# Smaller routing groups in a six-stage decoder kernel: 3, 3, 2 and 5, 3 tiles instead of 4, 4 and 4, 4, with the rows fetched in pieces of 2, 5 and the rest

## The chip, the core and the metric

One core of one Trainium2 chip (trn2) runs the whole kernel in one launch. The metric is device time in microseconds (us). TensorE (PE in the profile) multiplies matrices, VectorE (DVE) and ScalarE (ACT) work on elements, GpSimd (POOL) here does small norms and issues the indirect DMAs, SyncE (SP) issues all other DMAs. Each engine runs its own instructions strictly in the order in which they were written.

## The reference

Eight sequences ("tiles") of 128 tokens with 128 channels, float32, pass six residual stages, each with a layer norm ahead of it:

```
x = x + L0_attn(norm(x))    # 16 heads of 8, causal softmax, low-rank corrections   (SOFT)
x = x + L0_xattn(norm(x))   # linear attention on ctx, running sums over keys       (LINEAR)
x = x + L0_ffn(norm(x))     # 8 experts, hidden 256, the best 2 of each token       (K3)
x = x + L1_attn(norm(x))    # linear attention, 16 heads of 64, gated               (WIDE)
x = x + L1_xattn(norm(x))   # softmax attention on ctx                              (CROSS)
x = x + L1_ffn(norm(x))     # 8 experts, hidden 512, the best 1 of each token       (K6)
```

The two expert stages are the only ones in which tiles meet: tokens of several tiles are sorted by expert, so that one block of 128 rows needs one expert's weights.

## The kernel before

**Lanes and side stream.** Every engine's program is merged from four streams by `in_turn` (line 129), which reads a string of digits, `ORDER[engine]` (lines 50 to 83): a digit 0, 1 or 2 emits the next step of that attention lane, a 3 the next step of the side stream with the expert groups. A step is what stands between two `yield`s. On TensorE a SOFT or CROSS tile has 13 steps (xT, q, k, v, s01, s23, nmT, st01, st23, yq, yb, yT, o), a LINEAR tile 11 (the same without s01, s23 and nmT, and with z), a gate 2 (xT, logits), a WIDE tile 19 (xT, 8 projections, 8 products of states and outputs, 2 for the last projection), an expert group 1 and 3 more per block. Lane 0 takes tiles 0, 3, 6 through the first layer and then 1, 4, 7 through the second, lane 1 takes 1, 4, 7 and then 2, 5, lane 2 takes 2, 5 and then 0, 3, 6 (lines 93 and 94).

**An expert group.** `GROUPS3` and `GROUPS6` (lines 84 and 85) say which tiles are routed together; a group of n tiles is sorted into `blocks_of` = 8 + (slots - 8) // 128 blocks, where slots = 128 n times the experts per token (line 144): 15 blocks for each first-layer group (K3), 11 for each second-layer group (K6), 52 in all. A group does the following, in this order:

- VectorE waits for the logits of the group's last tile (`wait_logits`) and computes the sorting in 18 (K6) or 28 (K3) tiny operations (`dve_route3`, `dve_route6`, `dve_slots`), with one TensorE step in between (`pe_ranks`, line 1143).
- GpSimd scatters each tile's normalized rows to HBM (line 455, two per tile in K3, one in K6).
- SyncE waits for the block offsets, loads the weights of the first three blocks into a ring of three (line 401), waits for the scatters and fetches the sorted rows back in three pieces of 5 blocks (line 410, `PART`, `PARTS`).
- Per block: TensorE transposes the rows (line 1157), ScalarE copies them, TensorE multiplies up (line 1169 or 1199), ScalarE and VectorE make the hidden values, TensorE multiplies down (line 1177 or 1211), ScalarE copies the block out (line 946), SyncE stores it and loads the weights of the block three further on (lines 414 and 416).
- When all blocks are stored, GpSimd gathers each tile's rows (line 466; in K6 also a bias row, line 471), and VectorE adds them to the residual (lines 752 and 756, or 777 and 780). After K6 SyncE stores the tile (line 420).

A WIDE tile starts only when its residual is complete (`wait_row`, line 327: `acc_ready`); so tile t of the second layer waits for the whole first-layer group that holds t.

**Start.** GpSimd clears `xb_in` (line 491), and SyncE waits for that (line 391), clears every group's rows in HBM from it (line 393) and then loads the second layer's weights w4 and w5 (line 395).

Of the kernel before, what the change touches and what calls it, by code (L numbers as in the profile page):

```python
# [35 lines left out]
LAYOUT = {  # L36
    "x": [("x", B * D)],
    "consts": [("ident", 128), ("causal", T), ("causal_t", T), ("lower_t", T), ("neg_half", 1),
               ("q_lo", 1), ("k_lo", 1), ("rank8", 8), ("iota", 16), ("steps", 8), ("one8", 8)],
    "w1": [("wqk", 2 * NG * 128), ("wv", D), ("wo", D), ("bqk", 2 * NG), ("bv", D), ("bo", D)],  # L40
    "ctx": [("ctx_t", B * T)],
    "w2": [("wqk", 2 * NG * 128), ("wv", D), ("wq", D), ("wo", D), ("bqk", 2 * NG), ("bv", D), ("bq", D),
# [6 lines left out]

ORDER = {  # L50
    "pool": (
        "3301202100221010203333331332011013333201333313333333032102213332303313302213333001203333333320333302"
        "3333333313"
    ),
    "dve": (
        "0001132212000000023200002022311111122122020211200011010000003000022110002200211112003222000220212020"
        "2022110221112120010010211001121102020202011222211110022220200102211222122000000000001110011001210111"
        "0121002200220030333333330313322232312323200300302323200222022010113021032111212121110012103001101313"
        "1103000210330000030300310031131001113130300033111101331111131313331131311313331113113131113311111113"
        "3221233010120122120002020001323013333231333031333330333330203330230020001022010211020202202212112222"  # L60
        "0100022132123111000103101110011311311100300320221233112122332232302021303101031113130311121233122232"
        "3322322112332210121212223321332233223222322222222222223300033122221200001220000321321220020100103301"
        "0101000000001110020211012221112111110010001221231303330300200111303222333313332231122302011111202010"
        "1021122002010232000000201023102002002022000020110200001032221200003222222002100022022000203001332323"
        "00222000332033220333333333333333333333333333333330"
    ),
    "act": (
        "0010221201000002201120200101201120212201221021010102212001002022010010002201221200211112012202201022"
        "1001200111031000021300330133333330313033131331033333333311311331313333313113331133133331122020020102"
        "0020200200122312120012112100111112023133132300303033013313330221322332333330323331132113312331323233"  # L70
        "3222312332332232233322222000100000010021201221210101112110002112200120010212220222320333013102311303"
        "100003300003301332203033230223110303333323322230020002020333233333333333333333330333333"
    ),
    "pe": (
        "0010012120212000201020120021201000121210122010012022120011002002002220101212101202102102022010120200"
        "2101212102020101001202112010212203010010202220210102112000012010101031233133133033030031031033103133"
        "1013033131333133131331313131333131133133333331111112122000220011020020123002020012212021010020212211"
        "0201012110122101230131310330310332013233011302332031233231331323023132331312332123121332310332321322"
        "3123233232232322322222220200201021010002002001120102010101021121201012001210110312022021011012022021"
        "0212323020132330103013302130313002030300103031023303220200033120323223010320332303303232303202020120"  # L80
        "20020203333332333330333333333333333333333333"
    ),
}
# [12 lines left out]

SHARED = {
# [51 lines left out]
def build(nc, ins, out):  # L149
    ctx = ExitStack()  # L150
    with ctx:
# [3 lines left out]
        def sem(name):  # L155
            return ctx.enter_context(nc.semaphore(name))
# [37 lines left out]
        lanes = []  # L194
        for i in range(LANES):
            lane = {}
# [37 lines left out]
        def visits(i):  # L234


            made, count = [], {key: 0 for key in SHARED}
            for stage, t in [(stage, t) for t in FRONT[i] for stage in (SOFT, LINEAR, GATE3)] + \
                    [(stage, t) for t in BACK[i] for stage in (WIDE, CROSS, GATE6)]:
                kind = stage["kind"]  # L240
                tiles = (BACK if any(stage is q for q in (WIDE, CROSS, GATE6)) else FRONT)[i]
                made.append(lanes[i] | stage | dict(stage=stage, t=t, lane=i, first=t == tiles[0], count=dict(count)))
# [20 lines left out]
        paths = [visits(i) for i in range(LANES)]  # L263

        xb_in = sb("xb_in", [128, BLOCKS_MAX, D])
        rows_in = [sem(f"rows_in_{i}") for i in range(PARTS)]
        xbT = sb("xbT", [128, 2, 128])
        w_ring = sb("w_ring", [128, WRING, 2 * HID6 + C6])
        w_in = [sem(f"w_in_{i}") for i in range(WRING)]
# [113 lines left out]
        @block.sync  # L383
        def _(sp):
            sp.dma_start(loaded["consts"][:], ins["consts"]).then_inc(load["consts"], 16)
            sp.dma_start(lora_in[:], ins["lora"]).then_inc(load["lora"], 16)
            for name in ("x", "w1", "ctx", "w2"):
                sp.dma_start(loaded[name][:], ins[name]).then_inc(load[name], 16)
            sp.dma_start(mask_in[:], ins["mask"]).then_inc(load["mask"], 16)
            sp.dma_start(loaded["gates"][:], ins["gates"]).then_inc(load["gates"], 16)  # L390
            sp.wait_ge(prepared, 1)
            for f, g in groups:
                sp.dma_start(g["xs"].rearrange("(b p) d -> p b d", p=128), xb_in[:, 0:g["nb"], :]).then_inc(zeroed, 16)
            for name in ("w4", "w5"):
                sp.dma_start(loaded[name][:], ins[name]).then_inc(load[name], 16)

            def weights(f, g, b):
                m = g["m"] + b
                row = sp.value_load(g["offset"][0:1, b:b + 1], min_val=0, max_val=7 * 128)
                name, n = ("w3", 3 * HID3) if f is F3 else ("w6", 2 * HID6 + C6)  # L400
                sp.dma_start(w_ring[:, m % WRING, 0:n], ins[name][bass.ds(row, 128), :]).then_inc(w_in[m % WRING], 16)

            for f, g in groups:
                sp.wait_ge(f["route"], g["base"] + f["offset_at"])
                for b in range(WRING):
                    weights(f, g, b)
# [914 lines left out]
def over_rows(v):  # L1321
    return np.broadcast_to(v[None, :], (128, v.shape[0]))


def lay_out(a):
# [10 lines left out]
            "iota": over_rows(np.arange(16)), "steps": over_rows(128 * np.arange(8)), "one8": np.ones((128, 8)),  # L1336
        },
        "ctx": {"ctx_t": a["ctx_1024"].transpose(2, 0, 1).reshape(D, B * T)},
    }
# [47 lines left out]
```

## Time and profile before

| | |
|---|---|
| three runs | 628.13, 632.40, 633.19 us, median 632.4 us |
| the profiled execution: own time | 629.7 us |
| its span, first to last instruction | 627.9 us |
| busy share of the span | PE 78%, PEld (weight loads) 60%, DVE 58%, ACT 37%, POOL 20% |
| mean granted TensorE clock | 0.864 of full speed |
| DMA | 45.81 MB, mean 73 GB/s |

1.8 us lie outside the span. A stretch's row of the windows view gives the busy time of each engine, the number of its instructions and the granted clock; busy time multiplied by the granted clock is called "full-clock work" below, since a stretch with many stalls is also granted less clock, and its instructions then take longer for the same work.

### The profile page before, as it was taken

To read this page: it belongs to the slowest core of one execution; us is meant where nothing else is said; L and a number is where in the kernel's file an instruction comes from. 1 tells how busy PE (TensorE), PEld (TensorE's weight loads), DVE (VectorE), ACT (ScalarE), POOL (GpSimd) and SP (SyncE) were. 2 spreads that over 40 slices of the span, in tenths; PEclk is the share of its full clock that TensorE was granted. 3 is DMA by queue.
4 is the path that set the end of the run, shared out by engine and by line. 5 is a ranking of instruction groups with operands and counts; after the bars stand their busy time and mean duration, and the time that the engine had idled before them with its cause. 6 is when DMAs were issued, how large, how long until landed. Compare 5 with 4: busy or idle time off the path is not lost.

```text
span 627.9 us, 10650 instructions
## 1 busy us (share of the span) xinstructions
PE 489.2 (78%) x3904; PEld 375.4 (60%) x3904; DVE 365.4 (58%) x1065; ACT 232.7 (37%) x662; POOL 125.3 (20%) x235
## 2 busy tenths in 40 slices
PE   3897689887778888599989988698979999515660
PEld 1655566656547766456767666566748797314550
DVE  2665685675866555689756665787673766221111
ACT  1325422334244335144535344355254553301220
POOL 5100211102420100345201011701221020520004
PEclk9969866777787789799989999899698999757995
DMA  9900000000005234100133331100051332133441
GB/s 298 367 20 3 1 1 2 1 1 1 27 21 156 95 114 120 28 17 27 48 104 112 112 98 46 31 1 2 1 162 40 103 94 81 46 127 93 148 122 50
DMA packets 32884, 45.81 MB, mean 73 GB/s; under 512 B 3232, under 2 KB 24352, under 8 KB 32704
## 3 DMA queue, kind: packets, MB, share of 16 engines
q1 hardware_dynamic: 31040, 41.46, 21.4%
q0 software_dynamic: 1792, 3.67, 2.1%
q8 instruction: 31, 0.51, 0.4%
q14 instruction: 21, 0.17, 0.1%
HBM read 36.21 MB, written 8.91 MB: 72 GB/s over the span
## 4 chain that ended last, share of the span: by engine, by line
PE 49%; DVE 19%; DMA 11%; ACT 7%; issue 6%; POOL 6%; SPq 2%; POOLq 0%; DVEq 0%; ACTq 0%
PE PS L1169 4%; PE PS L1040 4%; PE PS L1243 4%; DMA w_ring<-in_w_dram 4%; PE PS L1199 3%; PE PS L1110 3%; PE PS L1044 3%; PE PS L1066 3%; DMA xb_in<-f_xs 2%; PE PS L1085 2%; DVE lane_qks L521 2%; PE PS L1061 2%; PE PS L1240 2%; DVE lane_xn L513 2%; PE PS L1280 2%
## 5 line engine op out<-in xcount | busy, mean ns | idle before, releaser
L426 POOL TENSOR_TENSOR lane_ve<-lane_mv,lane_eps 128x1 f32<-128x1 f32 x48 | 10.9, 227 | 341.9 <-DVE lane_mv L509 341.9
L907 ACT ACTIVATE lane_qk<-PS,in_w 128x128 f32<-128x128 f32 x192 | 54.7, 377 | 31.6 <-PE PS L1040 25.6
L546 DVE TENSOR_REDUCE lane_mx<-PS 128x4 f32<-128x512 f32 x64 | 41.8, 684 | 23.9 <-PE PS L1066 23.6
L1243 PE MATMUL PS<-in_w,lane_xT 128*128 128x512 f32 x96 | 48.2, 609 | 3.2 <-DVE lane_p L805 3.1
L466 POOL DMA_INDIRECT y_in<-f_ys,f_slot x24 | 23.2, 967 | 115.5 <-DMA f_ys<-y_out_sb 110.0
L914 ACT ACTIVATE lane_p<-PS 128x512 f32<-128x512 f32 x64 | 35.6, 600 | 27.6 <-PE PS L1085 27.5
L770 DVE TENSOR_SCALAR hidden<-PS,w_ring 128x128 f32<-128x128 f32 x44 | 12.3, 354 | 48.9 <-PE PS L1199 48.9
L1169 PE MATMUL PS<-xbT,w_ring 128*128 128x128 f32 x240 | 36.2, 297 | 4.2 <-ACT xbT L938 2.2
L1157 PE MATMUL PS<-in_consts,xb_in 128*128 128x128 f32 x52 | 16.3, 314 | 25.8 <-DMA xb_in<-f_xs 20.1
L521 DVE SCALAR_TENSOR_TENSOR lane_qks<-lane_hi_v,in_consts,lane_qk 128x512 fp32r<-128x512 f32 x48 | 35.8, 746 | 0.8
L1110 PE MATMUL PS<-lane_p,lane_v 128*32 128x128 f32 x768 | 35.0, 340 | 1.5 <-ACT lane_p L914 1.4
L1169 PEld LDWEIGHTS PS<-xbT,w_ring 128*128 128x128 f32 x240 | 31.5, 204 | 7.0 <-issue 4.2
L1040 PE MATMUL PS<-lane_xT,in_w 128*128 128x128 f32 x192 | 33.1, 327 | 2.1 <-ACT lane_xT L895 2.0
L1199 PE MATMUL PS<-xbT,w_ring 128*128 128x128 f32 x176 | 27.9, 308 | 8.2 <-DMA w_ring<-in_w_dram 5.9
L895 ACT ACTIVATE lane_xT<-PS 128x128 f32<-128x128 f32 x48 | 13.2, 281 | 55.3 <-PE PS L1024 55.1
L926 ACT ACTIVATE lane_nm_yq<-PS 128x512 f32<-128x512 f32 x24 | 14.3, 596 | 50.5 <-PE PS L1110 49.3
L513 DVE TENSOR_SCALAR lane_xn<-in_x,lane_mv,lane_rs 128x128 f32<-128x128 f32 x32 | 22.6, 710 | 17.3 <-POOL lane_rs L428 17.1
L1040 PEld LDWEIGHTS PS<-lane_xT,in_w 128*128 128x128 f32 x192 | 29.1, 232 | 4.4 <-ACT lane_xT L895 2.5
L938 ACT ACTIVATE xbT<-PS 128x128 f32<-128x128 f32 x52 | 14.5, 279 | 46.4 <-PE PS L1157 46.1
L1199 PEld LDWEIGHTS PS<-xbT,w_ring 128*128 128x128 f32 x176 | 24.4, 214 | 11.9 <-DMA w_ring<-in_w_dram 7.6
L455 POOL DMA_INDIRECT f_xs<-xn_all,f_slot x24 | 24.1, 1005 | 31.8 <-DVE f_slot L672 15.3
L1110 PEld LDWEIGHTS PS<-lane_p,lane_v 128*32 128x32 f32 x768 | 25.8, 136 | 6.5 <-ACT lane_p L914 2.5
(171 smaller groups left out, 1137.3 us busy)
## 6 DMA issues: line engine op xcount, KB each, us to landing
w_ring<-in_w_dram SPq DMA_DIRECT2D x30, 384.0 KB, 3.1
w_ring<-in_w_dram SPq DMA_DIRECT2D x22, 514.0 KB, 3.6
f_ys<-y_out_sb SPq DMA_DIRECT2D x52, 64.0 KB, 1.5
xb_in<-f_xs SPq DMA_DIRECT2D x10, 320.0 KB, 6.2
in_w<-in_w_dram SPq DMA_DIRECT2D x1, 3072.0 KB, 13.5
f_xs<-xb_in SPq DMA_DIRECT2D x2, 960.0 KB, 9.2
in_w<-in_w_dram SPq DMA_DIRECT2D x2, 772.0 KB, 10.3
f_xs<-xb_in SPq DMA_DIRECT2D x2, 704.0 KB, 7.2
```

The lines of the kernel that those rows point to most:

```text
L455: e.indirect_dma_start(g["xs"], bass.IndirectOffsetOnAxis(ap=g["slot"][:, c, j:j + 1], axis=0), xn_all[:, t, :], None).then_inc(f["scatter ...
L466: e.indirect_dma_start(y_in[:, gather % GRING, c, :], None, g["ys"], bass.IndirectOffsetOnAxis(ap=g["slot"][:, c, j:j + 1], axis=0)).then_ ...
L513: e.tensor_scalar(xn, X[:, t, :], s["mv"][:, 0:1], s["rs"], ALU.subtract, ALU.mult).then_inc(up(s, "xn_ready"), 1)
L521: e.scalar_tensor_tensor(s["qks"][:, a:a + NG, :], s["hi"][:, a:a + NG, :], const["k_lo"] if a else const["q_lo"], s["qk"][:, a:a + NG, :] ...
L546: e.tensor_reduce(s["mx"][:, i, :], PS[:, (b1, b0)[i % 2], :].rearrange("p (g k) -> p g k", g=NG), AX.X, ALU.max).then_inc(up(s, "max_read ...
L907: last = e.activation(s["qk"][:, a + g, :], PS[:, bank, g * T:(g + 1) * T], ACT.Identity, bias=s["w"]["bqk"][:, a + g:a + g + 1])
L914: e.activation(s["p"][:, i].rearrange("p g q -> p (g q)"), PS[:, (b1, b0)[i % 2], :], ACT.Exp, scale=float(HD) ** -0.5).then_inc(up(s, "p_ ...
L1040: last = e.matmul(PS[:, b1, g * T:(g + 1) * T], s["wqk"][:, g, :], s["xT"], start=True, stop=True)
L1110: last = e.matmul(PS[QUAD * g:QUAD * (g + 1), b1, i * T:(i + 1) * T], s["v"][:, NG * i + g, :], s["p"][:, i, g, :], start=True, stop=True)
L1169: last = e.matmul(PS[:, bank_of(m), at:at + T], w[:, at:at + 128], xbT[:, m % 2, :], start=True, stop=True)
L1199: last = e.matmul(PS[:, bank_of(m), at:at + T], w[:, at:at + 128], xbT[:, m % 2, :], start=True, stop=True)
L1243: last = e.matmul(PS[:, bank, :], s["xT"], w[:, u % 2 * HALF4:(u % 2 + 1) * HALF4], start=True, stop=True)
```

## The change

The first-layer tiles are routed in groups of 3, 3 and 2 (13, 13 and 11 blocks), the second-layer tiles in groups of 5 and 3 (12 and 10 blocks): 59 blocks instead of 52, five groups instead of four. A group's rows are fetched in pieces of 2 blocks, 5 blocks and the remaining ones (`CUTS`). All four order strings are new. In GpSimd's string the clearing of `xb_in` moves behind the first LINEAR norm. Which lane takes which tile stays as it was; `PATHS` only writes it differently.

```
-GROUPS3 = ((0, 1, 2, 3), (4, 5, 6, 7))
-GROUPS6 = ((0, 1, 2, 3), (4, 5, 6, 7))
-BLOCKS_MAX = 15
-PART = 5
-PARTS = 3
+GROUPS3 = ((0, 1, 2), (3, 4, 5), (6, 7))
+GROUPS6 = ((0, 1, 2, 3, 4), (5, 6, 7))
+BLOCKS_MAX = 18
+CUTS = (0, 2, 7)
...
-FRONT = ((0, 3, 6), (1, 4, 7), (2, 5))
-BACK = ((1, 4, 7), (2, 5), (0, 3, 6))
+PATHS = ((("front", 0), ("front", 3), ("front", 6), ("back", 1), ("back", 4), ("back", 7)),
+         (("front", 1), ("front", 4), ("front", 7), ("back", 2), ("back", 5)),
+         (("front", 2), ("front", 5), ("back", 0), ("back", 3), ("back", 6)))
...
+        def parts_of(g):
+
+            ends = [*CUTS[1:], BLOCKS_MAX]
+            return [(a, min(b, g["nb"])) for a, b in zip(CUTS, ends) if a < g["nb"]]
...
-                for i in range(PARTS):
-                    a, b = i * PART, min((i + 1) * PART, g["nb"])
+                for i, (a, b) in enumerate(parts_of(g)):
                     sp.dma_start(xb_in[:, a:b, :], g["xs"].rearrange("(b p) d -> p b d", p=128)[:, a:b, :]).then_inc(rows_in[i], 16)
...
-            if b % PART == 0:
-                e.wait_ge(rows_in[b // PART], 16 * (g["k"] + 1))
+            if b in CUTS:
+                i = CUTS.index(b)
+                e.wait_ge(rows_in[i], 16 * len([q for _, q in groups[:g["k"] + 1] if len(parts_of(q)) > i]))
...
+    "pe": (
+        "0020102122001100120202102010210201202021121120210201011000200102100120212120201102201202202100101121"
+        "0302010122120210201201320130312012332012301330113033230033330133012330213213313020233203210130320331"
+        "3013030013313131300100100201221301022121220212102202210102110200023232300103303213323022031013031203"
+        "3230133231302303233003123312303320312331301332021303130131101011011121201210121203020212021021122020"
+        "0220100231033202203303123203123020303132332313302032330230123230231033032133012303301300120111100111"
+        "3010202112001122001002200221120223033233200321312322003233030213323210230320320332132332303231303132"
+        "303230321303321010210101010111133313333323330333333333333333333333"
+    ),
```

In the new TensorE string, counted by the steps above: the first block of the first group stands right behind step yq of SOFT tile 4; the last down-product of the first group stands behind step v of SOFT tile 7; the last down-product of the 5-tile group (K6) stands behind step st23 of CROSS tile 7 and step s01 of CROSS tile 5, whose s23 is two steps later; step st23 of that tile stands behind step yT of CROSS tile 7. In the new VectorE string the first two residual additions of the 5-tile group stand ahead of step inv of CROSS tile 7.

## Rows read from the trace of the kernel before

**Rows 1.** The page: busy time, share of the span, instructions of each engine.
```profile
PE 489.2 (78%) x3904; PEld 375.4 (60%) x3904; DVE 365.4 (58%) x1065; ACT 232.7 (37%) x662; POOL 125.3 (20%) x235
```

**Rows 2.** The page: shares of the chain that ended last.
```profile
PE 49%; DVE 19%; DMA 11%; ACT 7%; issue 6%; POOL 6%; SPq 2%; POOLq 0%; DVEq 0%; ACTq 0%
```

**Rows 3.** TensorE's timeline: start, us, engine, line, operation, [idle before].
```profile
148.75 1.94 PE L1110 MATMUL PS<-lane_p,lane_v 128*32 128x128 f32 x32 [0.18 <-ACT lane_p L914]
...
195.41 0.27 PE L1157 MATMUL PS<-in_consts,xb_in 128*128 128x128 f32 x1
...
196.15 0.29 PE L1132 MATMUL PS<-in_gates,lane_xT 128*128 128x8 f32 x2
...
220.30 0.39 PE L1132 MATMUL PS<-in_gates,lane_xT 128*128 128x8 f32 x2 [0.96 <-ACT lane_xT L895]
...
253.88 0.71 PE L1177 MATMUL PS<-w_ring,hidden 128*128 128x128 f32 x4 [0.94 <-DVE hidden L747]
...
265.55 0.33 PE L1024 MATMUL PS<-in_consts,lane_xn 128*128 128x128 f32 x1 [1.47 <-DVE lane_xn L513]
...
370.26 0.29 PE L1132 MATMUL PS<-in_gates,lane_xT 128*128 128x8 f32 x2
...
399.52 0.27 PE L1024 MATMUL PS<-in_consts,lane_xn 128*128 128x128 f32 x1
```

**Rows 4.** Windows: stretch, length, busy (x) of PE PEld DVE ACT POOL; PEclk, DMA, GB/s.
```profile
155.00:222.00 67.00, 53.35 (x442) 43.04 (x441) 46.62 (x134) 26.73 (x85) 14.86 (x24) 0.80 0.25 76
195.00:222.00 27.00, 22.74 (x183) 19.78 (x184) 18.84 (x54) 11.55 (x37) 3.10 (x8) 0.87 0.29 89
222.00:265.60 43.60, 32.93 (x270) 25.50 (x268) 23.06 (x59) 15.37 (x47) 6.76 (x11) 0.88 0.30 85
265.60:533.00 267.40, 240.35 (x1933) 184.53 (x1933) 184.53 (x535) 119.31 (x320) 55.33 (x98) 0.96 0.21 63
319.00:387.00 68.00, 63.47 (x563) 50.77 (x563) 40.87 (x115) 31.69 (x92) 5.91 (x14) 0.97 0.29 86
533.00:553.20 20.20, 10.91 (x114) 7.44 (x112) 6.52 (x31) 5.62 (x13) 9.14 (x12) 0.74 0.16 44
568.30:610.50 42.20, 29.44 (x187) 25.04 (x187) 6.76 (x24) 11.10 (x42) 0.00 (x0) 0.90 0.41 119
```

**Rows 5.** Groups by line: busy us, mean ns of one.
```profile
L1169 PE MATMUL PS<-xbT,w_ring 128*128 128x128 f32 x240 | 36.2, 297 | 4.2 <-ACT xbT L938 2.2 <-DMA w_ring<-in_w_dram 1.8
L1177 PE MATMUL PS<-w_ring,hidden 128*128 128x128 f32 x120 | 19.8, 290 | 1.1 <-DVE hidden L747 0.9
L1157 PE MATMUL PS<-in_consts,xb_in 128*128 128x128 f32 x52 | 16.3, 314 | 25.8 <-DMA xb_in<-f_xs 20.1 <-ACT y_out_sb L946 5.4
```

**Rows 6.** The chain that ended last, in order of time, from 531 us on.
```profile
531.77 1.16 PE PS L1211 x8
...
543.73 0.29 DVE in_x L777
...
558.79 0.97 POOL f_xs L455
...
560.06 4.96 DMA f_xs<-xn_all,f_slot
565.03 3.16 DMA xb_in<-f_xs
...
617.37 0.30 DVE in_x L777
...
624.62 0.30 DVE in_x L777
```

**Rows 7.** DMA issues: count, KB each, median us from issue to landing.
```profile
xb_in<-f_xs SPq DMA_DIRECT2D x10, 320.0 KB, 6.2
...
xb_in<-f_xs SPq DMA_DIRECT2D x2, 64.0 KB, 4.7
```

**Rows 8.** GpSimd's timeline at the second LINEAR norm.
```profile
64.70 0.19 POOL L426 TENSOR_TENSOR lane_ve<-lane_mv,lane_eps 128x1 f32<-128x1 f32 x1 [17.23 <-DVE lane_mv L509]
```

More of the change, by code:

```diff
@@ L38 @@
     "consts": [("ident", 128), ("causal", T), ("causal_t", T), ("lower_t", T), ("neg_half", 1),
-               ("q_lo", 1), ("k_lo", 1), ("rank8", 8), ("iota", 16), ("steps", 8), ("one8", 8)],
+               ("q_lo", 1), ("k_lo", 1), ("rank8", 8), ("iota", 20), ("steps", 8), ("one8", 8)],
     "w1": [("wqk", 2 * NG * 128), ("wv", D), ("wo", D), ("bqk", 2 * NG), ("bv", D), ("bo", D)],
@@ L51 @@
     "pool": (
-        "3301202100221010203333331332011013333201333313333333032102213332303313302213333001203333333320333302"
-        "3333333313"
+        "0210321002123103333332010210133333320333033312011233333320013333201213333002333332012333333330323133"
+        "3333310333"
     ),
     "dve": (
-        "0001132212000000023200002022311111122122020211200011010000003000022110002200211112003222000220212020"
-        "2022110221112120010010211001121102020202011222211110022220200102211222122000000000001110011001210111"
@@ L58 @@
[L58 to L62, printed above, removed]
@@ L63 @@
-        "0101000000001110020211012221112111110010001221231303330300200111303222333313332231122302011111202010"
-        "1021122002010232000000201023102002002022000020110200001032221200003222222002100022022000203001332323"
-        "00222000332033220333333333333333333333333333333330"
+        "0002231123100000002220000110111322122221222101011100003322020020200201100011100100022202222210211202"
+        "0101101120010121011221010002021002212000012110222122113120031323230323030333302211313131323233311203"
@@ new lines @@
+        "2031010120301000001000032202320211203031031101332022002202322121312311311002010130312013201103000212"
+        "3110312332232232100113300010133111302003000030300110101010031133032231103211330313333300333320232330"
+        "2333023322023101221313120122002220220220021031222112013110111323012213001233100000100202332003030222"
+        "2312312002203203111133003030011332002311032000223130121133331111102011101331102121130131231313103131"
+        "3233220303303323201232112301330032333020020121320311322221022023221212200103330010320201102002030030"
@@ L66 @@
+        "1232232233022220302230323030010302323100000030123112233123311100100101113310131032130302323330133332"
+        "3303103201022121000301231231221010111220011210022013222022000002022022022302222000113101222222220220"
+        "223000300001002211011122232111111330033300001133230331111133333333133333333333203333333333"
     ),
     "act": (
-        "0010221201000002201120200101201120212201221021010102212001002022010010002201221200211112012202201022"
-        "1001200111031000021300330133333330313033131331033333333311311331313333313113331133133331122020020102"
@@ L70 @@
-        "0020200200122312120012112100111112023133132300303033013313330221322332333330323331132113312331323233"
-        "3222312332332232233322222000100000010021201221210101112110002112200120010212220222320333013102311303"
-        "100003300003301332203033230223110303333323322230020002020333233333333333333333330333333"
+        "0021022110000020222012110120000121221221201011100002121200210022001101000002222213121101330312233012"
+        "2321330231311301303333333331233003020330213303331303030310030311330021122013122122012220220101010101"
@@ L73 @@
+        "2231300030303233323302133303333132023332023330213333233133331320103030113013110111120121220220102210"
+        "2202321000000303322333223013320133131333303321203322302332133333300300331023011110111020021112100120"
+        "0220202002232233013322310033332323200133330322332323231133332003303302011011101130333133333333333333"
+        "332333333"
     ),
     "pe": (
-        "0010012120212000201020120021201000121210122010012022120011002002002220101212101202102102022010120200"
-        "2101212102020101001202112010212203010010202220210102112000012010101031233133133033030031031033103133"
@@ L77 @@
[L77 to L81, printed above, removed]
-    ),
-}
@@ L237, in visits @@
             made, count = [], {key: 0 for key in SHARED}
-            for stage, t in [(stage, t) for t in FRONT[i] for stage in (SOFT, LINEAR, GATE3)] + \
-                    [(stage, t) for t in BACK[i] for stage in (WIDE, CROSS, GATE6)]:
+            stages = {"front": (SOFT, LINEAR, GATE3), "back": (WIDE, CROSS, GATE6)}
+            for stage, t in [(stage, t) for half, t in PATHS[i] for stage in stages[half]]:
                 kind = stage["kind"]
-                tiles = (BACK if any(stage is q for q in (WIDE, CROSS, GATE6)) else FRONT)[i]
-                made.append(lanes[i] | stage | dict(stage=stage, t=t, lane=i, first=t == tiles[0], count=dict(count)))
+                first = not any(s["stage"] is stage for s in made)
+                made.append(lanes[i] | stage | dict(stage=stage, t=t, lane=i, first=first, count=dict(count)))
                 for key, kinds in SHARED.items():
@@ L265, in build @@
         xb_in = sb("xb_in", [128, BLOCKS_MAX, D])
-        rows_in = [sem(f"rows_in_{i}") for i in range(PARTS)]
+        rows_in = [sem(f"rows_in_{i}") for i in range(len(CUTS))]
         xbT = sb("xbT", [128, 2, 128])
@@ L1335, in lay_out @@
             "k_lo": np.where(in_quadrant == 2, -1.0, 0.0), "rank8": over_rows(np.arange(8, 0, -1)),
-            "iota": over_rows(np.arange(16)), "steps": over_rows(128 * np.arange(8)), "one8": np.ones((128, 8)),
+            "iota": over_rows(np.arange(20)), "steps": over_rows(128 * np.arange(8)), "one8": np.ones((128, 8)),
         },
```

## The prediction

> **What bounds the kernel now.** I read the page's busy times first: TensorE is busy for 78% of the span, VectorE for 58% [rows 1]; nothing is full over the whole. The chain that ended last is 49% TensorE, 19% VectorE, 11% DMA [rows 2]: work on several engines in turn. So I read stretches. Full-clock work (busy time by granted clock) per us says how well a stretch is packed [rows 4]. From 155 to 222 us it is 53.35 x 0.80 / 67 = 0.64, in the part from 195 on, where blocks run too, 22.74 x 0.87 / 27 = 0.73; from 222 to 265.6 us 0.66; from 265.6 to 533 us 240.35 x 0.96 / 267.4 = 0.86; from 319 to 387 us, where two or three lanes and a group run at once, 0.905, the best. Then comes a tail of one group alone: routing from 553.2 us, blocks from 568.3 to 610.5 us, end at 627.9 us.
>
> The poor stretches have a cause in TensorE's timeline [rows 3]. Lane 2 has its last first-layer logits at 196.15 us and lane 0 at 220.30 us, but the first WIDE tile starts at 265.55 us, after the first group of 15 blocks (195.41 to 254.6 us, 3.95 us each): lane 2 stands still for 69 us, lane 0 for 45 us. The second group does the same on a smaller scale: lane 0 is ready at 370.26 us and starts its next tile at 399.52 us.
>
> **The change, part by part.** *More work.* A first-layer block costs TensorE 36.2 / 30 + 19.8 / 30 + 16.3 / 52 = 2.18 us busy [rows 5], about 2.0 at full clock, since its stretches were granted 0.87 to 0.97 [rows 4]. Seven more make 14.0. The second layer has 22 blocks as before, but one moves out of the tail (12 and 10): by the tail's row 29.44 x 0.90 / 11 = 2.4 [rows 4]. Ahead of the last routing TensorE so gets 16.4 us more. VectorE gets a fifth group's routing (some 28 operations of about 0.19 us, an estimate) and two operations per block, some 11 us in all; it idles for 83 us between 265.6 and 533 us, which hides it, and costs up to 11 us if just these places are full. ScalarE's copies and tanh and 2.7 MB more of weights are hidden likewise: 120 of 267 us busy, DMA share 0.21 [rows 4].
>
> *An earlier start.* In the new order the first block stands behind step yq of SOFT tile 4, which ended at 148.75 + 1.94 = 150.7 us [rows 3]. All that the lanes do ahead of it is the same in both kernels. So I start the account at 150.7 us instead of 195.4 us.
>
> *The account.* Before, the work from 150.7 us to the last routing was 2.7 (up to 155 us, at 0.64) + 42.7 + 29.0 + 230.7 + 8.1 = 313.2 us of full-clock work [rows 4]; now 313.2 + 16.4 = 329.6. First part, up to the last block of the first group, which now stands behind step v of SOFT tile 7 (about 220 us before): 2.7 + 42.7, and 13 blocks where 27 / 3.95 = 6.8 ran, so 6.2 x 2.0 = 12.4 more: 57.8. Last part, after the 5-tile group: about 10. Between them 329.6 - 57.8 - 10 = 261.8.
>
> Two rates have to be chosen. The first part mixes three lanes with blocks, which the trace shows only with two lanes or fewer (0.73, the lower end); with other stages it shows 0.905 (the upper end). I take 0.80, nearer the row of the same stages: 57.8 / 0.80 = 72.3, so 223.0 us. For the middle the ends are 0.863, what the trace has with its idle lanes, and 0.905; the lanes now wait less, so I take 0.875: 261.8 / 0.875 = 299.2, so 522.2 us.
>
> *The last hand-over gets worse.* Before, 20.2 us lie between the first second-layer group's last block and the next routing [rows 4]. The first addition of its rows came at 543.73 us, 10.8 us after that block's end at 532.9 us [rows 6]: copy, store, GpSimd's gathers. In the new VectorE order CROSS tile 7's inv is queued behind that addition, TensorE's yT behind inv, and CROSS tile 5's st23 behind yT. So st23 comes some 12 us after the last block. From the addition to the routing 553.2 - 543.73 = 9.5 us passed before; st23, yq, yb and inv, which then came ahead of it, are some 5.5 us more (an estimate): 27 us in all, to 549.2 us. Bounds: 20, if tile 5 is not late, and 32.
>
> *The tail gets shorter.* One scatter less is 560.06 - 558.79 = 1.27 us [rows 6]; one block less 42.2 / 11 = 3.84 us [rows 4], paced by the weight loads, which don't change; one tile's gathers less (624.62 - 617.37) / 3 = 2.42 us [rows 6]. A first piece of 2 blocks: pieces of 320 KB land after 6.2 us, of 64 KB after 4.7 us [rows 7]; a 128 KB piece lies between, so it gains 0 to 1.1 us, of which I take 0.6; the 3.16 us of the last fetch [rows 6] is the ceiling. Its later pieces are issued right behind it, and blocks take 3.84 us each, so they are in time. Together 8.1 of 627.9 - 553.2 = 74.7 us, leaving 66.6 us. Ahead of the tail the smaller piece is inside the rates.
>
> The Trainium skill (DMA: Bandwidth & Descriptors, Rules for kernel authors) advises large transfers and says that small ones pay mostly overhead; by it the small piece would gain nothing and the sum be 0.6 us higher, which the rows of 64 KB and 320 KB, not proportional to size, half bear out.
>
> *The clearing of xb_in, later.* GpSimd has 17.23 us of idle time at that place [rows 8], which hides some 2 us of memset; the transfers that follow fall where the first lanes use no DMA. I cost it at nothing; without the cover it is 2 us. The transfers no longer meet the first loads, for which I allow up to 1 us of gain.
>
> *Sum.* 549.2 + 66.6 = 615.8 us of span, 617.6 us with the 1.8 us around it. The profiled execution (629.7 us) was faster than the median of the runs (632.4 us) by a factor of 1.0043; so 620 us for a median.
>
> **The rivals.** *A, denser.* Removing the idle lanes could pack the whole way as the best stretch, 0.905: 319.6 / 0.905 = 353.1, so 503.8 + 27 + 66.6 = 597.4 us, 602 us as a median. For it: weight loads were busy only 50.77 of 68 us in that stretch against 63.47 for the matmuls [rows 4], so TensorE was not at its end. Against it: the first-layer stages had VectorE busy for 46.62 of 67 us, and where they ran beside blocks they reached 0.73.
> The Trainium skill (Perfetto Trace Analysis, Identifying the Most-Contended Engine) holds that matmul busy time is a poor measure of TensorE's headroom and weight-load busy time a better one; by it the trace speaks for A.
>
> *B, the extra blocks eat it.* The lanes' own latency, not their idle neighbours, limits packing; then the old rates stay, 0.733 and 0.863: 57.8 / 0.733 + 261.8 / 0.863 = 78.9 + 303.4, so 533.0 + 27 + 66.6 = 626.6 us, 631 us as a median: no change. For it: from 155 to 222 us the packing was 0.64 with most lanes at work [rows 4]. Against it: the 69 and 45 us.
>
> *C, slower: one hand-over more lies bare.* Between a group's last product (ends at 254.6 us) and the WIDE step that waits for it (265.55 us) pass 11 us of store, gather, addition and norm [rows 3]. The first layer now has three, and behind the third (tiles 6, 7) both lanes 0 and 2 wait, with lane 1's tile 5 alone to cover; GpSimd, waiting for the stored rows, has their next norms queued behind its gathers. If tile 5 has run out or is late itself, so that less than 11 us of its work is left, up to 11 us come on top of B: 637.6 us, 642 us as a median. Against it: by the order seven WIDE projections and the end of tile 4 stand in that gap.
>
> That the groups would not shrink can be left out: the block counts follow from line 144.
>
> **How the numbers follow.** Forecast 0.46, A 0.18, B 0.21, C 0.15. The forecast's own spread, with the hand-over from 20 to 32 us and the middle rate from 0.863 to 0.89, is about 610 to 630 us. I give 602 to 640 us: A down to its value and B inside, C and the far side of A left out. A measurement of this kernel can tell about 1% from no change, so from 626 to 639 us is "the same". Faster: A and nearly all of the forecast, 0.63; the same: B and the forecast's edge, 0.23; slower: C, 0.14.
>
> **What would show it right or wrong.** The first block of the first group near 150 us, its last near 223 us, the first WIDE tile near 234 us (265.6 before); full-clock work per us near 0.80 up to there and 0.875 from there to the 5-tile group's last block near 522 us; the last routing near 549 us and 66.6 us from it to the end. A rate under 0.73 in the first part, a middle rate at or under 0.863, or a wait of over 5 us at the first WIDE tiles of any group would make the forecast wrong; a tail over 70 us would make the part that I hold for surest wrong.

## The result, and the profile after

The changed kernel takes 614.73 us (median of four runs, 610.52 to 615.33) beside 630.26 us for the kernel before, measured with it: ratio 0.968, interval 0.959 to 0.977. A second set of runs on another occasion gave 611.78 us beside 632.39 us, ratio 0.976, interval 0.969 to 0.982. (The ratios leave disturbed runs out, and the first counts two more runs of 605.29 and 610.96 us, so they are not the quotients of the medians.) So it is 2 to 3% faster; forecast were 620 us and a range of 602 to 640 us. The profiled execution took 610.52 us with a span of 608.6 us, forecast 615.8 us.

The page of the kernel after, busy times (beside [rows 1]) and, behind the dots, the shares of the chain that ended last (beside [rows 2]):

```profile
PE 485.2 (80%) x3968; PEld 378.5 (62%) x3996; DVE 370.8 (61%) x1107; ACT 236.1 (39%) x684; POOL 125.9 (21%) x236
...
PE 38%; DVE 15%; DMA 9%; POOL 7%; issue 6%; ACT 4%; SPq 1%; POOLq 0%; DVEq 0%; ACTq 0%
```

Seven more blocks, and TensorE is busy for 4 us less (by the count of weight loads 28 matmul records are missing, under 1%). TensorE's timeline after, at the places that the prediction named (before: [rows 3]):

```profile
155.95 0.48 PE L1164 MATMUL PS<-in_consts,xb_in 128*128 128x128 f32 x1
...
217.70 0.71 PE L1184 MATMUL PS<-w_ring,hidden 128*128 128x128 f32 x4
...
232.09 0.45 PE L1126 MATMUL PS<-in_consts,lane_y 128*128 128x128 f32 x1 [2.34 <-DVE lane_y L609]
232.60 0.48 PE L1030 MATMUL PS<-in_consts,lane_xn 128*128 128x128 f32 x1
...
337.48 0.47 PE L1030 MATMUL PS<-in_consts,lane_xn 128*128 128x128 f32 x1 [5.09 <-DVE lane_xn L519]
...
346.54 0.30 PE L1030 MATMUL PS<-in_consts,lane_xn 128*128 128x128 f32 x1
...
517.82 1.39 PE L1218 MATMUL PS<-w_ring,hidden 128*128 128x128 f32 x11
...
542.98 0.21 PE L1149 MATMUL PS<-f_pad,lower_tb 128*128 128x32 bf16 x1 [1.68 <-DVE f_expert L738]
...
556.58 0.45 PE L1164 MATMUL PS<-in_consts,xb_in 128*128 128x128 f32 x1 [13.31 <-DMA xb_in<-f_xs]
```

The first block starts at 155.95 us, the first group ends at about 218.2 us, the first WIDE tile starts at 232.60 us (265.55 before), the 5-tile group ends at 519 us, the last routing stands at 542.98 us. Windows of the same kernel between these points (columns as in [rows 4]):

```profile
156.00:218.20 62.20, 55.39 (x494) 48.06 (x492) 46.14 (x134) 31.68 (x108) 9.46 (x23) 0.94 0.24 76
218.20:519.00 300.80, 268.83 (x2266) 209.19 (x2282) 212.98 (x637) 135.27 (x376) 64.86 (x114) 0.96 0.25 76
...
519.00:543.00 24.00, 12.14 (x122) 8.68 (x124) 9.70 (x40) 5.41 (x13) 11.09 (x14) 0.71 0.17 47
556.50:593.60 37.10, 26.26 (x170) 22.36 (x170) 5.63 (x20) 10.52 (x39) 0.00 (x0) 0.91 0.41 127
```

Full-clock work per us is 55.39 x 0.94 / 62.2 = 0.837 in the first part and 268.83 x 0.96 / 300.8 = 0.858 in the middle.

Of the 19.3 us that the span fell, the way from the end of step yq of SOFT tile 4 to the last routing gave 402.5 - 387.1 = 15.4 and the tail 74.7 - 65.6 = 9.1; the start took 5.2 back (150.7 to 155.9 us).

### The profile page after: what moved, and what is told of

It reads as the page before. It is cut to its first block, busy times and chain, and to the rows that moved or that the text cites. A ratio compares the mean times of both kernels' runs of the same rounds, so it can differ in the third digit from the quotient of the medians.

```text
span 608.6 us, 10947 instructions
## 1 busy us (share of the span) xinstructions
PE 485.2 (80%) x3968; PEld 378.5 (62%) x3996; DVE 370.8 (61%) x1107; ACT 236.1 (39%) x684; POOL 125.9 (21%) x236
## 3 DMA queue, kind: packets, MB, share of 16 engines
q1 hardware_dynamic: 34912, 45.59, 23.8%
## 4 chain that ended last, share of the span: by engine, by line
PE 38%; DVE 15%; DMA 9%; POOL 7%; issue 6%; ACT 4%; SPq 1%; POOLq 0%; DVEq 0%; ACTq 0%
PE PS L1176 5%; DMA w_ring<-in_w_dram 4%; PE PS L1250 3%; PE PS L1206 3%; POOL y_in L472 3%; PE PS L1287 2%; PE PS L1091 2%; DVE lane_mx L552 2%; PE PS L1116 2%; PE PS L1218 2%; DMA y_in<-in_b_dram,f_expert 2%; PE PS L1046 2%; PE PS L1247 2%; POOL lane_rs L434 2%; PE PS L1086 2%
## 5 line engine op out<-in xcount | busy, mean ns | idle before, releaser
L432 POOL TENSOR_TENSOR lane_ve<-lane_mv,lane_eps 128x1 f32<-128x1 f32 x48 | 11.3, 235 | 354.8 <-DVE lane_mv L515 354.8
L1176 PE MATMUL PS<-xbT,w_ring 128*128 128x128 f32 x296 | 43.1, 291 | 1.7 <-ACT xbT L944 1.4
L1176 PEld LDWEIGHTS PS<-xbT,w_ring 128*128 128x128 f32 x296 | 37.5, 199 | 4.7 <-issue 2.9
L1164 PE MATMUL PS<-in_consts,xb_in 128*128 128x128 f32 x59 | 18.7, 316 | 21.3 <-DMA xb_in<-f_xs 16.6
L1116 PE MATMUL PS<-lane_p,lane_v 128*32 128x128 f32 x768 | 32.7, 328 | 2.1 <-ACT lane_p L920 2.1
L519 DVE TENSOR_SCALAR lane_xn<-in_x,lane_mv,lane_rs 128x128 f32<-128x128 f32 x32 | 25.8, 806 | 13.5 <-POOL lane_rs L434 13.3
L944 ACT ACTIVATE xbT<-PS 128x128 f32<-128x128 f32 x59 | 16.4, 278 | 43.8 <-PE PS L1164 43.5
L1206 PE MATMUL PS<-xbT,w_ring 128*128 128x128 f32 x176 | 26.6, 298 | 7.9 <-DMA w_ring<-in_w_dram 6.5
L1091 PEld LDWEIGHTS PS<-lane_qa,lane_qks 32*128 32x128 f32 x256 | 21.1, 227 | 16.7 <-issue 16.7
L966 ACT ACTIVATE hidden<-PS 128x256 f32<-128x256 f32 x37 | 14.3, 388 | 41.9 <-PE PS L1176 41.8
```

What stands on the lines that cost most here:

```text
L519: e.tensor_scalar(xn, X[:, t, :], s["mv"][:, 0:1], s["rs"], ALU.subtract, ALU.mult).then_inc(up(s, "xn_ready"), 1)
L1091: last = e.matmul(PS[:, bank, g * T:(g + 1) * T], s["qks"][rows, NG + g, :], s["qa"][rows, g, :], start=False, stop=True, skip_group_check ...
L1116: last = e.matmul(PS[QUAD * g:QUAD * (g + 1), b1, i * T:(i + 1) * T], s["v"][:, NG * i + g, :], s["p"][:, i, g, :], start=True, stop=True)
L1176: last = e.matmul(PS[:, bank_of(m), at:at + T], w[:, at:at + 128], xbT[:, m % 2, :], start=True, stop=True)
L1206: last = e.matmul(PS[:, bank_of(m), at:at + T], w[:, at:at + 128], xbT[:, m % 2, :], start=True, stop=True)
```

## The experiments

**The start.** The same stretch, 14 to 76 us, of the kernel before and of the kernel before with new second-layer groups, whose first-layer strings are the same:

```profile
14.00:76.00 62.00, 51.52 (x427) 38.15 (x427) 38.12 (x107) 26.01 (x79) 7.92 (x19) 0.86 0.31 108
```

```profile
14.00:76.00 62.00, 53.85 (x408) 39.75 (x412) 34.89 (x95) 23.03 (x68) 6.64 (x17) 0.75 0.32 111
```

The profiled execution of before had been granted 0.86 here and got through 427 matmuls; the other, with the same instructions, 0.75 and 408 (412 by the weight loads). It reached step yq of SOFT tile 4 at 152.8 us, 4.1 us later. So some 4 of the 5.2 us lost at the start belong to the execution from which the prediction was made, not to the change. The new start order shows the same spread. The kernel with fewer blocks, an experiment below, has the changed kernel's order up to its first block and was granted 0.81 here, the changed kernel itself 0.72:

```profile
14.00:76.00 62.00, 51.84 (x421) 38.62 (x421) 39.43 (x98) 25.96 (x77) 9.22 (x18) 0.81 0.36 121
```

```profile
14.00:76.00 62.00, 53.42 (x365) 39.86 (x369) 35.59 (x93) 22.56 (x67) 9.34 (x18) 0.72 0.35 113
```

The first block came at 150.9 us there, as forecast, and at 155.95 us here. Whether the clearing had a part in it was put to the test by moving the clearing of `xb_in` back to the front of GpSimd's order in the changed kernel (an order string, put in words):

```
-pool order: prep0 behind the first LINEAR norm
+pool order: prep0 first
```

> The changed kernel with the clearing of xb_in moved back to the head of GpSimd's order, as in the kernel before. My account: within 1 us of the changed kernel, and the first block of the first group still near 156 us. Rival: the clearing's transfers at 54 to 68 us, or its memset, hold the first lanes, and are why the first group starts at 156.0 us and not at 150.7 us: then it starts near 151 us and the whole is 4 to 5 us shorter.

The ratio is 0.968 (0.963 to 0.973) and the first block comes at 155.5 us, as expected: no cost of the clearing's place can be measured.

**The pieces.** The old sizes in the changed kernel, and the new ones in the kernel before:

```
-CUTS = (0, 2, 7)
+CUTS = (0, 5, 10)
```

> The changed kernel with the old pieces (5, 5 and the rest), all else as changed. My account: the tail grows by the 0.6 us of the first piece and the earlier groups by no more than as much each, so 0 to 3 us over the changed kernel (ratio to the kernel before 0.968 to 0.973). Rival: the blocks wait for their rows at the head of each of the five groups, and the small first piece carries the gain: 5 us or more.

> The kernel before with the new pieces (2, 5 and the rest) alone, its groups and order as they were. My account: 0.6 us less in the tail and up to 1 us less at each of the three other groups, so 0 to 4 us under the kernel before (ratio 0.994 to 1.0). Rival: the pieces are a large part of the gain: 6 us or more less (ratio under 0.99).

With the old pieces the changed kernel has 0.975 (0.969 to 0.980), within the interval of the one with the new. In the trace the way from the last routing to its first block takes 14.7 us instead of 13.6, and the ten blocks then 36.4 instead of 37.1: 0.4 us. By the medians (614.95 us) it is 0.2 and 3.2 us over the changed kernel's two, where 0 to 3 us were expected. The kernel before gains 1.2% with the small pieces (0.988, interval 0.983 to 0.994), more than expected; its tail is 72.5 us instead of 74.7. The Trainium skill (DMA: Bandwidth & Descriptors, Rules for kernel authors) advises large transfers and calls those under 64 KB mostly overhead. Here three unequal pieces, the first of 128 KB and so above that size, made neither kernel slower.

**One layer at a time.** Second layer 4 and 4 again in the changed kernel (the edit shown); the same with the old pieces; and only the second layer changed in the kernel before, which is this edit the other way round. In each the order strings were fitted to the groups:

```
-GROUPS6 = ((0, 1, 2, 3, 4), (5, 6, 7))
+GROUPS6 = ((0, 1, 2, 3), (4, 5, 6, 7))
```

> The changed kernel with the second-layer tiles routed 4 and 4 again (11 and 11 blocks); the first-layer groups of 3, 3, 2 and the pieces of 2, 5 and the rest stay. My theory, that the second-layer groups pay through the tail: the last group costs one block (3.8 us), one scatter (1.3 us) and one tile's gathers (2.4 us) more, 7.5 us behind the last routing; ahead of it one block less of work, and the last hand-over stands by the old 20 us instead of 24: so 3 to 6 us slower than the changed kernel in all, ratio to the kernel before about 0.975. Rival, that the second-layer groups are the main thing, by shortening the way to the last hand-over: over 10 us slower, ratio over 0.985. Rival, that they give nothing (what the tail loses in work the lanes pay ahead of it): ratio 0.965 to 0.971.

> Only the first-layer groups changed to 3, 3 and 2: second layer in 4 and 4, pieces of 5, 5 and the rest (with the later clearing, which cost nothing). If the parts add up from the kernel with both (0.982) and the small pieces alone (0.988): 0.990 to 0.997, so that the first-layer groups by themselves give under 1%. Rival, that the first-layer groups carry most of the gain and the small pieces give little beside them: 0.980 to 0.986.

> The kernel before with only the second-layer tiles routed 5 and 3 (order strings fitted to that). The first layer keeps its groups of 4 and 4, so tile 4 (the fifth of the new group) has its second-layer logits only near 474 us by the trace of before, and the 12 blocks of the 5-tile group can't begin before. My theory, that the two halves of the change need each other: the tail is 7 us shorter, but the group ends near 545 to 555 us instead of 533, with nothing beside its last blocks: no gain, ratio 1.0 to 1.02. Rival, that the parts add: ratio 0.988 (7.5 us from 630).

The ratios to the kernel before, with intervals:

| | second layer 4, 4 | second layer 5, 3 |
|---|---|---|
| first layer 4, 4, old pieces | 1 | 1.044 (1.036 to 1.053) |
| first layer 3, 3, 2, old pieces | 0.989 (0.983 to 0.995) | 0.975 (0.969 to 0.980) |
| first layer 4, 4, new pieces | 0.988 (0.983 to 0.994) | not run |
| first layer 3, 3, 2, new pieces | 0.982 (0.975 to 0.990) | 0.968 and 0.976 |

The halves do not add. Groups of 5 and 3 are worth 1.4% on top of the new first-layer groups (0.6% by the second measurement of the changed kernel) and cost 4.4% without them, in the one order tried, more than the 0 to 2% expected. The small pieces, down a column, are ahead by 0.7 to 1.2% in all three pairs (by none in the last pair if 0.976 is taken); only the first pair is clear of noise. So they may carry about a third of the whole gain, or nothing beside the new groups. Second-layer groups of 4 and 4 cost the changed kernel 4 to 7 us by the medians (618.68 us), about the 3 to 6 expected. The new order strings go with the new groups in every run, so what the orders give by themselves is not shown. Windows of the kernel with the second layer alone, from the routing of its 5-tile group to the last routing:

```profile
477.00:498.30 21.30, 13.32 (x94) 8.72 (x93) 9.20 (x26) 7.16 (x13) 5.28 (x5) 0.90 0.40 124
498.30:565.40 67.10, 57.50 (x504) 49.27 (x509) 30.33 (x95) 27.41 (x87) 4.35 (x11) 0.93 0.28 82
565.40:584.30 18.90, 1.65 (x10) 1.08 (x9) 5.67 (x25) 0.83 (x3) 10.82 (x13) 0.59 0.23 59
```

Tile 4 belongs to this group, and with first-layer groups of 4 and 4 it is among the late ones: the routing stands at 477 us, where the changed kernel has it at 438.5. The twelve blocks end at 565.4 us, and TensorE then has 1.65 us of work in 18.9 us, for no lane is left to cover the last hand-over. The first-layer groups bring tile 4 forward (its WIDE tile starts at 346.54 us, 399.52 before), and the 5-tile group needs that. Whether the first-layer groups alone carry most of the gain or under 1%, their own run (0.989, between its two expectations) does not settle.

**The price of a block: more.** Two empty blocks more in each first-layer group of the changed kernel, spread over the group's steps in the order strings (the edited part of the line):

```
-nb=blocks_of(n * T * choices)
+nb=blocks_of(n * T * choices) + 2 * (choices - 1)
```

> The changed kernel with two more (empty) blocks in each of the three first-layer groups, spread evenly over the group's place in the order. My account: TensorE is packed to some 0.84 to 0.86 in these stretches, so six blocks of 2.0 us full-clock work cost 14 us (10 to 18). Rival, hidden blocks: they fill what is idle between the lanes' steps: 4 us or less. Rival, a chain of weights, store and next load sets the pace of a group: each block costs the pace of the tail, 3.8 us, together 23 us.

The ratio is 1.015 (1.009 to 1.022), the median 640.3 us: 25.6 us over the changed kernel, 4.3 us a block, about twice the prediction's price (2.0 / 0.875 = 2.3 us) and nearest the rival of a chain (23 us).

**The price of a block: fewer.** The last two blocks of each first-layer group hold no tokens for these inputs, so they can also go (the edited part of the line; the order strings without their steps):

```
-nb=blocks_of(n * T * choices)
+nb=blocks_of(n * T * choices) - 2 * (choices - 1)
```

> The changed kernel with 11, 11 and 9 blocks in the first-layer groups instead of 13, 13 and 11; it leaves out the last two blocks of each, which hold no tokens for these inputs but may for others. Six blocks less, as the experiment with two more in each group had six more (+26 us by the medians). Theory A, a block costs its work on TensorE, as the prediction has it (2.0 us at full clock, at a rate of 0.875: 2.3 us): 14 us less than the changed kernel, ratio 0.945 to 0.949. Theory B, a block costs what the added ones did, 4.3 us each, since the chain of a block is what lengthens its stretch: 26 us less, ratio 0.925 to 0.930. Theory C, the lanes set the stretches at the size that the groups now have, and blocks begin to cost only beyond it: under 6 us less, ratio over 0.958.

> The changed kernel itself once more, unaltered, beside the two others of this call. If the four runs behind its first ratio (0.968, interval 0.959 to 0.977) stand for it: 0.965 to 0.971, with a narrower interval. Rival, that its profiled execution (610.5 us, the fastest of its four runs) was a lucky one: 0.972 to 0.978. Its start up to step yq of SOFT tile 4 is expected within 2 us of 153 us, where the kernel with the old first-layer groups and new second-layer groups had it too (152.8), and not at the 148.7 us of the profile from which the prediction was made.

The outcome is that of theory C, and beyond it: 622.12 us, ratio 0.995 (0.991 to 0.999), where the unaltered changed kernel, measured with it, has 611.78 us and 0.976. (That is the ratio of the rival, though its median is not above the first 614.73 us; its first block came at 155.55 us, as expected.) Six blocks less, in this order, give nothing; the kernel is even some 2% slower. Windows from the first to the last block of the three first-layer groups, of the kernel with 15, 15, 13 blocks, of the changed kernel with 13, 13, 11 (its first row stands above: 62.20 us), and of the one with 11, 11, 9:

```profile
157.40:228.80 71.40, 59.17 (x522) 51.18 (x518) 48.47 (x138) 34.16 (x114) 9.45 (x23) 0.94 0.26 79
276.80:346.40 69.60, 61.48 (x569) 50.05 (x568) 44.63 (x122) 30.42 (x92) 6.43 (x16) 1.00 0.25 82
390.70:453.10 62.40, 57.60 (x511) 47.21 (x511) 33.11 (x99) 26.47 (x80) 4.97 (x12) 0.95 0.27 81
```

```profile
265.60:325.30 59.70, 55.76 (x539) 46.61 (x541) 42.96 (x118) 28.67 (x86) 6.43 (x16) 1.00 0.25 81
369.50:424.70 55.20, 52.13 (x480) 43.32 (x485) 30.93 (x95) 24.99 (x74) 4.76 (x12) 0.95 0.23 72
```

```profile
150.90:217.60 66.70, 55.89 (x470) 47.59 (x466) 45.40 (x130) 30.69 (x102) 9.39 (x23) 0.86 0.19 57
...
266.80:327.30 60.50, 53.52 (x517) 43.64 (x515) 41.53 (x114) 27.18 (x80) 6.44 (x16) 1.00 0.22 64
...
370.30:429.90 59.60, 52.65 (x459) 43.23 (x459) 30.04 (x91) 23.07 (x68) 4.85 (x12) 0.89 0.18 50
```

Divide each length by its blocks. With 15, 15, 13: 4.76, 4.64, 4.80 us a block; with 13, 13, 11: 4.78, 4.59, 5.02; with 11, 11, 9: 6.06, 5.50, 6.62. From the changed kernel's size on the stretch grows with its blocks; below that it does not shrink, so something else sets it, by my reading the lanes' steps that the order puts into it. (The first stretch with 11 blocks began 5 us earlier, by its start's clock, and ended at 217.6 us, where the changed kernel had 218.2.) The change sits at the bend. What an added block costs can be taken apart: the three stretches with more blocks are 26.3 us longer, and TensorE is busy in them for 15.0 us more, 2.5 us a block and near the price of the prediction, and idle for 11.3 us more, which that price left out. The idle part shows in TensorE's waits from 157 to 548 us of the kernel with more blocks (line waited for, us in total, times, longest), and below them those of the changed kernel from 156 to 520 us:

```profile
PE PS L1164 <- ACT y_out_sb L952: 8.8, 17, 1.2
...
PE PS L1176 <- ACT xbT L944: 7.7, 17, 0.5
```

```profile
PE PS L1176 <- ACT xbT L944: 1.4, 4, 0.5
...
PE PS L1164 <- ACT y_out_sb L952: 1.1, 3, 0.4
```

Both are the block's own chain, the transposed rows and the output block that ScalarE has to copy first. How far the order that I gave the added blocks makes these waits is open; and whether an order written for 11, 11 and 9 blocks, with the hand-over moved forward, would gain from them was not tried.

**The hand-overs.** In the changed kernel GpSimd's norm of the first WIDE tile stands behind all six gathers of the group, and VectorE's additions of the 5-tile group ahead of the last tiles' steps. Each was moved alone, then both (order strings, put in words; W0.rs is GpSimd's norm of WIDE tile 0, ga0 a gather of the first tile, a0 and b0 its two additions; with the norms VectorE's statistics of these tiles move too):

```
-pool: ga0 ga0 ga1 ga1 ga2 ga2 W0.rs       (and W3.rs likewise)
+pool: ga0 ga0 ga1 ga1 W0.rs ga2 ga2
...
-dve: K60.a0 ... K60.b4 ahead of and between the steps of CROSS tiles 7 and 5
+dve: a0 b0 behind C7.y; a1 b1 a2 b2 behind C5.y; a3 b3 and a4 b4 behind the last gate's ag and logits
```

> The changed kernel; in GpSimd's order the norms of the first two WIDE tiles that each need a first-layer group stand behind the gathers of their own tile and the next (the first group's) or the first of the second group's instead of behind all six, and VectorE's statistics of these tiles follow their own additions. The first WIDE tile can start 4 to 5 us earlier (at 228 instead of 232.6 us) and that behind the second group 2.5 us earlier. If hand-overs lie bare (a wait of TensorE with no other work): 5 to 7 us faster, ratio 0.957 to 0.961. Rival, that other lanes' work covers them, or that the time comes back at the next wait: 0 to 2 us, ratio 0.965 to 0.968.

> The changed kernel; VectorE's ten additions of the 5-tile group's rows are moved behind the steps of the last CROSS tiles (two behind each of five steps up to the last logits) and GpSimd's norm of tile 7 stands right behind the third tile's gathers. My theory, that the last hand-over (24 us from the group's last product to the last routing) is long because TensorE's and VectorE's last tile steps are queued behind additions that wait for gathers: 3 us less, from 24 to 21 us, ratio 0.962 to 0.966. Rival, that the store, the gathers and the norm set it themselves: 24 us as it was, ratio 0.968.

The early norms gave nothing: ratio 0.980 (0.973 to 0.988). VectorE's and then TensorE's timeline of that kernel say why (the last fence is VectorE in the changed kernel):

```profile
226.86 0.34 DVE L519 TENSOR_SCALAR lane_xn<-in_x,lane_mv,lane_rs 128x128 f32<-128x128 f32 x1
230.91 0.35 DVE L758 SCALAR_TENSOR_TENSOR in_x<-y_in,f_w,in_x 128x128 f32<-128x128 f32 x1 [3.71 <-DMA y_in<-f_ys,f_slot]
...
232.38 0.28 DVE L609 TENSOR_TENSOR lane_y<-PS,lane_inv 128x128 f32<-128x128 f32 x1
```

```profile
232.71 0.47 PE L1126 MATMUL PS<-in_consts,lane_y 128*128 128x128 f32 x1 [4.49 <-DVE lane_y L609]
232.98 0.42 PE L1030 MATMUL PS<-in_consts,lane_xn 128*128 128x128 f32 x1
```

```profile
231.75 0.28 DVE L609 TENSOR_TENSOR lane_y<-PS,lane_inv 128x128 f32<-128x128 f32 x1
...
232.21 0.34 DVE L519 TENSOR_SCALAR lane_xn<-in_x,lane_mv,lane_rs 128x128 f32<-128x128 f32 x1
```

The first group ended at 216.1 us here, 2.3 us earlier than in the changed kernel. The WIDE tile's input was ready 11.1 us behind that end instead of 14.1, but in TensorE's order it stands behind LINEAR tile 6's yT, whose y is queued on VectorE behind the third tile's addition, and that waits for a gather which the earlier norm had pushed back. The wait did not go; it moved to the next thing in line. The late additions did what was expected of them in the trace, 20.8 us from the 5-tile group's last product to the last routing instead of 23.8:

```profile
519.32 2.05 PE L1218 MATMUL PS<-w_ring,hidden 128*128 128x128 f32 x16 [0.42 <-DVE hidden L776]
...
542.14 0.21 PE L1149 MATMUL PS<-f_pad,lower_tb 128*128 128x32 bf16 x1 [2.02 <-DVE f_expert L738]
```

But their ratio, 0.969 (0.963 to 0.974), can't be told from the changed kernel's. So both were moved, with the third addition behind LINEAR tile 6's y as well:

> The changed kernel with the late additions of the last hand-over (3.1 us less between the 5-tile group's last product and the last routing) and, for the first WIDE tile, the earlier norm of the first experiment on norms, now with VectorE's additions of the third tile and their wait behind step y of LINEAR tile 6, and step inv of that tile ahead of the second tile's additions. My theory, that with the norm moved early the first WIDE tile stood behind TensorE's yT of LINEAR tile 6, whose y was queued on VectorE behind the third tile's addition: now 2 to 4 us from the group's last product, 12 us instead of 15 to 17 us, and all later steps as much earlier; with the last hand-over 5 us in all, ratio 0.958 to 0.962. Rival, that what is gained at the first WIDE tile comes back before the second group: ratio 0.962 to 0.966 by the last hand-over alone.

The median is 611.4 us beside 611.78 for the changed kernel, the ratio 0.977 (0.970 to 0.984): no gain that can be measured. TensorE's wait ahead of yT fell to 1.08 us, the first WIDE tile came 13.2 us behind the group's last product instead of 14.2, and the last hand-over took 20.1 us. The first hand-over is not bare: some 9 us of LINEAR tile 6's and SOFT tile 7's steps stand in it in TensorE's order. A version better than the changed kernel was not found.

## Why the prediction was right in sum and wrong in steps

- **Start** (forecast 150.7 us, was 155.9): late by 5.2 us, of which 4.1 also lie between two executions of the same instructions, granted 0.86 and 0.75. The premise that the lanes do the same ahead of it was not quite so: in TensorE's strings six small steps of lanes 0 and 2 (LINEAR tile 3's yb, yT and o and the gate's xT behind it, SOFT tile 5's o, LINEAR tile 5's xT) moved behind this step.
- **First part** (72.3 us, was 62.2): mis-sized twice. The rate was 0.837, not 0.80, and the work 52.1 us, not 57.8: the row up to 222 us, from which I took the lanes' share, has lane 0's last first-layer logits in it [rows 3], while in the kernel after LINEAR tile 6 of that lane still has its steps from st01 on to do when the group ends (its yT at 232.09 us). That share went into the middle.
- **Middle** (299.2 us at 0.875, was 300.8 at 0.858): the length held by luck, the reason didn't. The rate is below the 0.863 at which I had said that the forecast would be wrong: removing the lanes' idle time did not pack TensorE more densely. It held because the work, 258.1 us, was less than the 261.8 that I had put there, though it took over what the first part left. Why the whole has 318.8 us instead of the 329.6 of the account, I can't say in full. One part is the unit: from 14 us to the end of step yq of SOFT tile 4, the same 929 weight loads, full-clock work is 112.97 x 0.79 = 89.2 us in the execution of before and 116.90 x 0.73 = 85.3 us in that of the kernel with new second-layer groups. A sum in this unit is no better than such a spread of 4%, and 4% of 329.6 is 13 us.
- **Seven more blocks** (some 16 us by the account): the step that failed. In the orders tried, six blocks less give no time back, so up to the size that the groups now have a block is free; from there on it costs 4.3 us, not 2.3. Work divided by one rate can't say either: in the first stretch the rate is 0.72 with 11 blocks, 0.837 with 13 and 0.78 with 15. The account so had 398.5 us for the way on which 387.1 passed.
- **Pieces** (0.6 us in the tail, nothing of their own ahead of it): too small for the kernel before, which gained 5.4 us by the medians, 2.2 of them in the tail of the one profile; open for the changed kernel.
- **Last hand-over** (27 us, was 24.0) and **tail** (66.6, was 65.6): right in kind, the first 3 us too long; the last routing to the first block took 13.6 us, the ten blocks 37.1, the end 14.9.
- **Clearing, VectorE's 11 us**: the first is hidden, by an experiment; that the second is, only the sum says.
- **Sum** (615.8 us of span, was 608.6): its parts are off by +5.2, -10.0, +1.6, -3.0 and -1.0 us. That they leave 7.2 us is in part luck, since the start's loss covers half of the first part's error.

Of the rivals, *A, denser* is out: the rate over the way was 0.837 and 0.858, not 0.905. Its rule had a true half: the weight loads, busy for 209.19 of 300.8 us in the middle, said that TensorE had room. The Trainium skill (Perfetto Trace Analysis, Identifying the Most-Contended Engine) has TensorE's headroom judged by that busy share; the blocks that could go without a gain agree with it. That the room becomes pace did not follow. *B* had the rate of the middle (0.858 against its 0.863) and missed the first part (0.733). *C*'s bare hand-over came in part, behind the second group and not the third: a wait of 5.09 us ahead of the WIDE tile, which I had named as a mark against the forecast. With the early norms that tile came 9.9 us behind its group's last product instead of 12.0, but the next WIDE tile, of the other lane, 22.8 us behind it instead of 21.1, so the gain did not last.

## What to carry to other kernels

Price added work by what fills the same stretch, not by a rate: find which chain is as long as the stretch (here a group's blocks, 4.6 to 5.0 us each, against the lanes). Here blocks within that length were free, and one beyond it cost its work and idle time on top (2.5 and 1.9 us). Ask of a grouping when its last member is ready; a regrouping that is worth about 1% behind another one cost 4.4% without it. And measure the same stretch in a second execution before a difference of a few us at the start is given to a change.

## What the chip showed that was not expected

With work taken away the granted clock was lower. From the first to the last block of the first group TensorE was busy for 55.89 us with 11 blocks and 55.39 us with 13, at a clock of 0.86 and 0.94; in the third group it was 0.89 and 0.95. In the second group both had 1.00, and there the shorter work only left more idle time. Over whole executions the twelve runs with fewer blocks were granted 0.839 to 0.862, the six of the changed kernel measured with them 0.855 to 0.871. The Trainium skill (TensorE: Matmul & The Clock Gate, What's actually happening) says that the gate follows how busy the engine has lately been; the rows of the first and third group agree. That the clock alone makes the kernel with fewer blocks slower is not shown, and in the first group the two executions had also started at different clocks (0.81 and 0.72).

The same instructions were granted 0.86 in one execution from 14 to 76 us and 0.75 in another, with 4 us between them at step yq of SOFT tile 4. By the end of the first group's blocks the slower one was ahead, at 253.7 us against 254.6. On the way there it was granted more, 0.96 against 0.85 from 195 to 218 us and 1.00 against 0.95 from 218 to 254 us. Whether that alone gave the time back is not shown.
